# Two key and query stacks in turn, the sum term as a ninth channel of each piece, split by VectorE

**Trace summary.** How to read it: one execution, slowest core, us unless ns; L and a number is a source line. 1 busy time by engine, 2 the same in 40 slices (tenths; PEclk the granted TensorE clock), 3 DMA queues, 4 the chain that set the end, 5 groups by cost and what they waited for, 6 DMA issues and landing times.

```text
span 223.5 us, 5324 instructions
## 1 busy us (share of the span) xinstructions
PE 182.7 (82%) x1749; PEld 135.5 (61%) x1749; DVE 130.8 (59%) x490; ACT 136.9 (61%) x237; POOL 103.0 (46%) x162
## 2 busy tenths in 40 slices
PE   0277746997979696989899997897996999999980
PEld 0146312443434343444569995787895999999980
DVE  4579918082837373686723679855900576677751
ACT  2115966488888786898975484813140577777740
POOL 6751604733333423392434614578840155554552
PEclk9999995699999998899999999999999799999997
DMA  4700090848576766659700000032773343333100
GB/s 97 188 0 1 5 193 16 165 123 154 131 144 142 133 151 124 158 111 221 241 0 4 0 0 3 24 120 72 226 135 85 104 109 103 97 109 92 41 8 0
DMA packets 45307, 21.40 MB, mean 96 GB/s; under 512 B 32076, under 2 KB 43343, under 8 KB 45280
## 3 DMA queue, kind: packets, MB, share of 16 engines
q1 hardware_dynamic: 42480, 17.23, 34.5%
q0 software_dynamic: 1504, 3.17, 4.7%
q10 hardware_dynamic: 1296, 0.67, 1.4%
HBM read 9.36 MB, written 4.81 MB: 63 GB/s over the span
## 4 chain that ended last, share of the span: by engine, by line
PE 41%; DVE 17%; DMA 15%; POOL 13%; SPq 6%; issue 5%; POOLq 1%; ACT 1%; DVEq 0%; ACTq 0%
DMA arena<-stackB 11%; PE psum L1531 10%; PE psum L1540 9%; SPq L362 5%; PE psum L1247 5%; POOL slots L519 5%; POOL stackA L453 4%; PE psum L1234 2%; DMA slots<-rec,pos 2%; PE psum L1455 2%; POOL rr L424 2%; DVE bn L823 1%; DMA xin<-in_x 1%; PE psum L1298 1%; PE psum L1323 1%
## 5 line engine op out<-in xcount | busy, mean ns | idle before, releaser
L602 ACT ACTIVATE arena<-psum 128x1024 f32<-128x1024 f32 x64 | 63.6, 1029 | 8.1 <-PE psum L1234 7.6
L579 POOL DMA_INDIRECT out<-arena x23 | 22.6, 983 | 32.6 <-DVE arena L1191 32.6
L1247 PE MATMUL psum<-arena,vaug 128*32 128x256 f32 x512 | 36.2, 402 | 0.2 <-ACT oT L618 0.2
L1234 PE MATMUL psum<-arena 64*128 64x256 bf16 x256 | 24.3, 286 | 5.5 <-issue 2.8
L1540 PE MATMUL psum<-w2s,hj 128*128 x184 | 25.1, 280 | 0.6 <-ACT hj L762 0.6
L1180 DVE TENSOR_TENSOR hpre<-psum,b1j 128x512 f32<-128x512 f32 x23 | 15.9, 692 | 16.2 <-PE psum L1531 16.1
L1531 PE MATMUL psum<-tTj,w1j 128*128 128x128 f32 x184 | 25.3, 282 | 0.0
L1540 PEld LDWEIGHTS psum<-w2s,hj 128*128 128x128 f32 x184 | 23.0, 197 | 0.8 <-issue 0.8
L1531 PEld LDWEIGHTS psum<-tTj,w1j 128*128 128x128 f32 x184 | 23.2, 198 | 0.0
L453 POOL TENSOR_TENSOR stackA<-cf,ones 128x32 bf16<-128x32 f32 x7 | 9.3, 1331 | 29.5 <-DVE cf L888 29.5
L762 ACT ACTIVATE hj<-hpre 128x512 f32<-128x512 f32 x23 | 14.5, 630 | 13.0 <-DVE hpre L1180 13.0
(11 more groups left out here) (208 smaller groups left out, 350.3 us busy)
## 6 DMA issues: line engine op xcount, KB each, us to landing
arena<-slots SPq DMA_DIRECT2D x23, 129.0 KB, 2.1
w1s<-in_w SPq DMA_DIRECT2D x8, 256.0 KB, 3.4
w2s<-in_w SPq DMA_DIRECT2D x8, 256.0 KB, 3.5
xin<-in_x SPq DMA_DIRECT2D x1, 768.0 KB, 8.0
slots<-padrec SPq DMA_DIRECT2D x5, 129.0 KB, 4.3
slots<-padrec ACTq DMA_DIRECT2D x4, 129.0 KB, 3.9
b2b<-in_b SPq DMA_DIRECT2D x1, 512.0 KB, 5.8
out<-arena POOLq DMA_INDIRECT x23
```

Of the source, the lines that this page charges most:

```text
L579: pool.indirect_dma_start(out_rows, bass.IndirectOffsetOnAxis(ap=recj[:, j, IDENT:].bitcast(I32), axis=0), oj[:, j, :], None, bounds_check ...
L602: act.activation(expo[j % 4][:, :, :, :].rearrange("p t e n -> p t (e n)"), lg_view(j % 2), ACT.Exp).then_inc(s("exp_ready"), 1)
L1234: i = pe.matmul(logit_banks[j % 2][e][:, t * N:t * N + N], keysT[p][rows, t, j, :], qrysT[p][rows, :, j, :], start=True, stop=True)
L1247: i = pe.matmul(pv_bank[32 * jj:32 * jj + 32, half * N:half * N + N], vaug[p][:, t, 4 * g + jj, :], expo[(2 * g + jj // 2) % 4][:, jj % 2, ...
```

**Old kernel.**

| what | value |
|---|---|
| median of 3 runs | 223.26 us (222.84 to 224.73) |
| the profiled execution | 225.28 us, span 223.5 us |
| TensorE, ScalarE, VectorE, GpSimd busy | 182.7, 136.9, 130.8, 103.0 us |
| start of each split (`pieces`, L875) | 13.10, 21.95, 34.18, 46.05, 57.48, 68.94, 80.3, 91.9 us |
| one split in the loop, L875 to the end of L904 | 3.88 us |
| DMA arena<-stackB in the chain that ended last | 10.6% of the span |
| SyncE's queue at L362, and GpSimd at L453, in that chain | 4.8% and 3.9% |

**Task.**

```python
qk = (x @ Wqk).reshape(b, n, H, dh).transpose(0, 2, 1, 3)
v = (x @ Wv).reshape(b, n, H, dh).transpose(0, 2, 1, 3)
dot = jnp.einsum('bhnd,bhmd->bhnm', qk, qk)
q2 = jnp.sum(qk * qk, axis=-1)
logits = (2.0 * dot - q2[..., :, None] - q2[..., None, :]) / math.sqrt(dh)
attn = jax.nn.softmax(logits * tau, axis=-1)
out = jnp.einsum('bhnm,bhmd->bhnd', attn, v)
```

**Patch.** There are two stacks of each kind, used in turn by batch, and the split of batch n waits for the transposes of batch n-2 and no longer for those of n-1. A piece has nine channels, the eight of the key or query and the sum term, in places of ten columns; VectorE multiplies the sum into the ninth channel of `qx` and of `pf` and splits it with the others. `sum_pieces` on GpSimd and `first_sums` are gone. The ones stand beside the pieces in the ninth place of those that carry no sum. At the start four whole stacks are cleared, where two memsets cleared columns 48 to 63 of two.

```diff
-        ra = sb("ra", [P, T * H, DH])
+        ra = sb("ra", [P, T * H, EXT])            # EXT = DH + 1; PIECE = DH + 2; pf, rb, qx alike
-        stackA = sb("stackA", [P, T * H, SLOT], BF16)
-        stackB = sb("stackB", [P, T * H, SLOT], BF16)
+        stackA, stackB = [[x.rearrange("p (k c) -> p k c", c=SLOT) for x in
+                           (sb(f"stack{w}", [P, T * H * SLOT], BF16)[:, :],
+                            qrys_all[:, PAIRS * N + k * T * H * SLOT // 2:PAIRS * N + (k + 1) * T * H * SLOT // 2]
+                            .bitcast(BF16))]
+                           for k, w in enumerate("AB")]
...
                 sp.wait_ge(s("keys_ready"), n + 1)
-                sp.wait_ge(s("sums_ready"), n * 2 - 1)
                 ge(sp, s("logits_ready"), (n - 1) * 8)
                 sp.dma_start_transpose(keysT[n % 2].rearrange("p t j n -> p (t j) n"),
-                                       stackA[:, :, :].rearrange("p h c -> p (h c)"))\
+                                       stackA[n % 2].rearrange("p h c -> p (h c)"))\
...
             def pieces(n):
+                A, Bq = stackA[n % 2], stackB[n % 2]
+                slot = lambda m, k, w=DH: m[:, :, PIECE * k:PIECE * k + w]
                 dve.wait_ge(s("q_ready"), n + 1)
-                transposed(dve, "keys", n - 1)
-                transposed(dve, "qrys", n - 1)
+                transposed(dve, "keys", n - 2)
+                transposed(dve, "qrys", n - 2)
+                p8 = link.mark(dve.tensor_tensor(pf[:, :, 0:DH].rearrange("p (t h) d -> p t h d", t=T),
+                                                 q8.rearrange("p (t h) d -> p t h d", t=T),
+                                                 s2b[:, :, :].unsqueeze(1).broadcast_to([P, T, H, DH]), ALU.mult))
+                dve.wait_ge(s("sq_ready"), n + 1)
+                c = dve.reduce_sum(c0[:, :], sq[:, :, :].rearrange("p t (h d) -> p (t h) d", d=DH), AX_X)
+                c.then_inc(s("sum_ready"), 1)
+                dve.wait_ge(s("sum_ready"), n + 1)
+                neg = snegb[:, :, :].rearrange("p t h -> p (t h)").unsqueeze(2)
+                ca = link.mark(dve.tensor_tensor(qx[:, :, DH:EXT], c0[:, :].unsqueeze(2), neg, ALU.mult))
+                cb = link.mark(dve.tensor_tensor(pf[:, :, DH:EXT], c0[:, :].unsqueeze(2), neg, ALU.mult))
+                link.wait(ca)
+                a0 = link.mark(dve.tensor_copy(slot(A, 0, EXT), qx[:, :, :]))
+                link.wait(cb)
+                b0 = link.mark(dve.tensor_copy(slot(Bq, 3, EXT), pf[:, :, :]))
+                link.wait(a0)
+                a1 = link.mark(dve.tensor_tensor(ra[:, :, :], qx[:, :, :], slot(A, 0, EXT), ALU.subtract))
+                link.wait(b0)
+                b1 = link.mark(dve.tensor_tensor(rb[:, :, :], pf[:, :, :], slot(Bq, 3, EXT), ALU.subtract))
+                link.wait(a1)
+                a2 = link.mark(dve.tensor_copy(slot(A, 4, EXT), ra[:, :, :]))
+                link.wait(b1)
+                b2_ = link.mark(dve.tensor_copy(slot(Bq, 1, EXT), rb[:, :, :]))
+                link.wait(a2)
+                dve.tensor_tensor(slot(A, 5, EXT), ra[:, :, :], slot(A, 4, EXT), ALU.subtract)
+                dve.tensor_copy(A[:, :, PIECE:3 * PIECE].rearrange("p k (r d) -> p k r d", d=PIECE)[:, :, :, 0:DH],
+                                slot(A, 0).unsqueeze(2).broadcast_to([P, T * H, 2, DH]))
+                dve.tensor_copy(slot(A, 3), slot(A, 4)).then_inc(s("keys_ready"), 1)
+                link.wait(b2_)
+                dve.tensor_tensor(slot(Bq, 2, EXT), rb[:, :, :], slot(Bq, 1, EXT), ALU.subtract)
+                dve.tensor_copy(slot(Bq, 0), slot(Bq, 3))
+                dve.tensor_copy(slot(Bq, 5), slot(Bq, 3))
+                dve.tensor_copy(slot(Bq, 4), slot(Bq, 1)).then_inc(s("qrys_ready"), 1)
...
-            for buf in (stackA, stackB):
-                c = link.mark(dve.memset(buf[:, :, SUMCOL:SLOT], 0.0))
+            for buf in (*stackA, *stackB):
+                c = link.mark(dve.memset(buf, 0.0))
             link.wait(c)
-            dve.memset(stackA[:, :, SUMCOL + 3:SUMCOL + 9], 1.0)
-            dve.memset(stackB[:, :, SUMCOL:SUMCOL + 3], 1.0).then_inc(s("consts_ready"), 1)
+            for p in range(2):
+                for buf, one in ((stackA[p], (1, 2, 3)), (stackB[p], (0, 4, 5))):
+                    for k in one:
+                        c = link.mark(dve.memset(buf[:, :, PIECE * k + DH:PIECE * k + EXT], 1.0))
+            link.wait(c)
```

More of the change, by code:

```diff
@@ L39 @@
 SLOT = 64
-SUMCOL = 6 * DH
+EXT = DH + 1
+PIECE = DH + 2
 NEG = -1.0e30
@@ L133, in build @@
         hT = sb("hT", [P, N])
-        qs = sb("qs", [P, T, D])
+        qx = sb("qx", [P, T * H, EXT])
         vs = sb("vs", [P, T, D])
         sq = sb("sq", [P, T, D])
-        ra = sb("ra", [P, T * H, DH])
-        pf = sb("pf", [P, T * H, DH])
-        rb = sb("rb", [P, T * H, DH])
+        ra = sb("ra", [P, T * H, EXT])
+        pf = sb("pf", [P, T * H, EXT])
+        rb = sb("rb", [P, T * H, EXT])
         c0 = sb("c0", [P, T * H])
-        cf = sb("cf", [P, T * H])
-        rc = sb("rc", [P, T * H])
         ones = sb("ones", [P, T * H])
-        stackA = sb("stackA", [P, T * H, SLOT], BF16)
-        stackB = sb("stackB", [P, T * H, SLOT], BF16)
         arena = sb("arena", [P, 8 * T * N + 3 * PAIRS * N])
@@ L270, in build @@
                 "ln1_var ln1_scaled stack_fill keys_turned qrys_turned turned_act turned_dve",
-                "xn_ready xT_ready hT_ready qv_ready q_ready vs_ready v_ready sq_ready sum_ready sums_ready "
+                "xn_ready xT_ready hT_ready qv_ready q_ready vs_ready v_ready sq_ready sum_ready "
                 "keys_ready qrys_ready keysT_0 keysT_1 qrysT_0 qrysT_1 logits_ready exp_ready pv_done o_read "
@@ L288, in build @@
         block = ctx.enter_context(nc.Block())
+        q8 = qx[:, :, 0:DH]
         def steps(step):
@@ L359, in transpose_stacks @@
                 sp.wait_ge(s("keys_ready"), n + 1)
-                sp.wait_ge(s("sums_ready"), n * 2 - 1)
                 ge(sp, s("logits_ready"), (n - 1) * 8)
                 sp.dma_start_transpose(keysT[n % 2].rearrange("p t j n -> p (t j) n"),
-                                       stackA[:, :, :].rearrange("p h c -> p (h c)"))\
+                                       stackA[n % 2].rearrange("p h c -> p (h c)"))\
                     .then_inc(s(f"keysT_{n % 2}"), 16)
                 sp.wait_ge(s("qrys_ready"), n + 1)
-                sp.wait_ge(s("sums_ready"), n * 2)
                 sp.dma_start_transpose(qrysT[n % 2].rearrange("p t j n -> p (t j) n"),
-                                       stackB[:, :, :].rearrange("p h c -> p (h c)"))\
+                                       stackB[n % 2].rearrange("p h c -> p (h c)"))\
                     .then_inc(s(f"qrysT_{n % 2}"), 16)
@@ L449, in _ @@
             pool.memset(padrec[:, IDENT:REC].bitcast(I32), NOBODY).then_inc(s("pad_ready"), 1)
[L451 to L469, removed]
             def values(n, q):
@@ L483, in squares @@
                 ge(pool, s("sum_ready"), n)
-                pool.tensor_tensor(sq[:, :, :], qs[:, :, :], qs[:, :, :], ALU.mult).then_inc(s("sq_ready"), 1)
+                pool.tensor_tensor(sq[:, :, :].rearrange("p t (h d) -> p (t h) d", d=DH), q8, q8, ALU.mult)\
+                    .then_inc(s("sq_ready"), 1)
             rsqrts_of_ln1(1, 2 * T, 4 * T)
@@ L489, in _ @@
             squares(1)
-            sum_pieces(1)
             def rsqrt2(n, a, b_):
@@ L528, in step @@
                     squares(b + 2)
-                    sum_pieces(b + 2)
                 if b == 0:
@@ L532, in step @@
                 if b == B - 2:
-                    pool.wait_ge(s("consts_ready"), 8)
+                    pool.wait_ge(s("consts_ready"), 7)
                     rsqrt2(0, 0, UT)
@@ L594, in evac_qv @@
                 qv = qv_bank(n)[:, :].rearrange("p (t w d) -> p w t d", t=T, w=2)
-                act.activation(qs[:, :, :], qv[:, 0], ACT.Copy).then_inc(s("q_ready"), 1)
+                act.activation(q8.rearrange("p (t h) d -> p t h d", t=T), qv[:, 0].rearrange("p t (h d) -> p t h d", d=DH),
+                               ACT.Copy).then_inc(s("q_ready"), 1)
                 ge(act, s("v_ready"), n * 2)
@@ L856, in r2_at @@
                 return rr[:, 1, n * T + t:n * T + t + 1] if isinstance(n, int) else rr[:, 1, bass.ds(n * T + t, 1)]
[L858 to L868, removed]
@@ L879, in pieces @@
+                link.wait(cb)
+                b0 = link.mark(dve.tensor_copy(slot(Bq, 3, EXT), pf[:, :, :]))
                 link.wait(a0)
-                a1 = link.mark(dve.tensor_tensor(ra[:, :, :], q8, stackA[:, :, 0:8], ALU.subtract))
+                a1 = link.mark(dve.tensor_tensor(ra[:, :, :], qx[:, :, :], slot(A, 0, EXT), ALU.subtract))
                 link.wait(b0)
-                b1 = link.mark(dve.tensor_copy(stackB[:, :, 0:8], pf[:, :, :]))
-                dve.wait_ge(s("sq_ready"), n + 1)
@@ L884, in pieces @@
```

(20 more changed lines are left out.)

**Estimate beforehand.** VectorE's split, waiting for the last batch's transposes, was taken to delay normalisation, TensorE and ScalarE, which would bound the loop. Terms: 2.0 - 1.4 - 2.7 - 2.0 = -4.1 us, so 219.1 us, range 215.0 to 223.3.

**Outcome.** The kernel now needs 3.2% less time.

The changed kernel takes 216.88 us (median, 216.79 to 217.19), against 224.0 us of the kernel before in the same comparison: a ratio of 0.968, 95% interval 0.962 to 0.974. Its profiled execution took 216.9 us, with a span of 215.1 us. Some executions of one and the same kernel take over 1.5% longer than its fastest: the medians and ranges of times in this document count them, the ratios and their intervals leave them out.

The account below looks back on a forecast made before the run.

Parts of the forecast that it names:

- the earlier key transpose: First key transpose, issued at 26.55 us, can go soon after the key copies ending at 24.75 us: about 1.4 us gained.
- the split moved into the idle time: Batch after 34 us: split and normalisation move into 5.51 us of VectorE idle time, taking back 2.7 us of ScalarE's idle.
- Later batches: Four following batches: a wait of some 1 us goes, VectorE's split grows; 0.5 us gained each, 2 us in all.
- the longer split: VectorE's split in the four later batches grows from 3.9 us by perhaps 0.5 us: nine channels, second product, extra copy.
- The strongest adverse case: Nine wide, unaligned pieces make VectorE's split take 5.5 us: 0.6 us lost per batch, about 226 us.
- The start: Clearing four whole stacks takes about 4.3 us instead of 0.55, plus twelve small memsets: first statistics about 2 us later.

Follow-up runs that it names:

- the free start: The changed kernel with each stack written at the start in two memsets, ninth and tenth columns together as one 32-bit word: 215.43 us, ratio 0.956.

**Why the prediction was right in kind and in range, and small in size.**

**The main cause.** Forecast were 4.1 us less, 219.1 us in a range of 215.0 to 223.3; measured were 7.1 us less. VectorE split the keys and queries of batch 2 only once the DMA transposes of batch 1 had landed, 5.51 us of idle time, and that late split delayed the normalisation, TensorE and ScalarE; the splits of the next four batches waited 0.61 to 1.33 us in the same way. Two stacks remove this. With two stacks alone, and the sum term left on GpSimd, the kernel took 215.76 us, against 224.11 us of the kernel before beside it, and its last division came 8.51 us earlier; with the ninth channel alone and one stack it took 221.95 us and the last division came 2.23 us earlier; the change, with both, takes 216.88 us and its last division comes 6.56 us earlier. With a second stack for batch 2 alone the first division came 3.24 us earlier. On top of two stacks the ninth channel, as written, costs 1.95 us up to the last division, mostly by its dear start; by the medians it costs 1.1 us, within the spread of the two comparisons.

**First two batches.** The prediction took 1.4 us for the earlier key transpose and 2.7 us for the split moved into the idle time, 4.1 us together. From the first statistics to the first division the changed kernel is 5.37 us shorter. With two stacks alone it is 3.8 us, with the ninth channel alone, which lets the transpose leave early, 1.1 us, and the sum of 4.9 us is near what both give. The mechanism was right and both halves of it are real; the split's half, 2.7 us, was taken about 1 us too small. Whether a low clock added to it stays open: with dummy matmuls that held the clock at 1.00 from 30 to 40 us, the kernel before reached the first division at the same time, 44.49 against 44.56 us, but the clock then fell to 0.57 from 40 to 44 us.

**Later batches, the step that was most mis-sized.** The prediction took a wait of some 1 us away from each of four batches and put the longer split against it at 0.5 us, "which leaves 0.5 us each, 2 us in all". From first to last division the change gives 4.16 us: 0.30, 0.49, 1.04 and 2.52 us in the first four stretches, -0.19 us in the fifth and nothing after it. Two terms were mis-sized. The longer split costs 0.33 us in the first of these stretches and about 0.1 us in the others, not 0.5: with two stacks and the old split they take 10.62, 10.34, 10.33 and 10.33 us, with the change 10.95, 10.42, 10.42 and 10.43 us. The clock was no term at all. A batch that had waited 1.74 us on TensorE then ran its matmuls at a mean clock of 0.87 and took 12.95 us; TensorE's busy time of 11.19 against 9.66 us puts 1.5 us of that batch down to the clock, which is a reading of the rows and not the result of a run that kept the clock up there. It was no single accident: all three profiled kernels in which the later splits wait have such a batch, of 12.95 to 12.99 us, and none of the five others has. With the normalisation early, TensorE waits 0.75 us there, the granted clock stays at 1.00, and the batch takes 10.43 us. The Trainium skill's page "TensorE: Matmul & The Clock Gate", in its part on the HAM clock gate, says that the throttled level is the default and that activity releases it; the trace agrees, as both falls in the loop follow a TensorE wait, of 2.83 and 1.74 us. Not every such wait is followed by one: after 1.78 us, at 74 us, the clock stayed at 1.00.

The prediction also read this gain as that of two stacks. It is not theirs alone: with one stack and the ninth channel the later batches take 10.42 to 10.48 us too, and the splits up to 79 us wait for no DMA. The chain from split to landed transposes lost GpSimd's 1.8 us and so fits into a batch; without either it did not fit.

**The longer split.** It was put at 0.5 us more than 3.9 us. It takes 4.23 us, 0.35 us more. The strongest adverse case, pieces of nine that slow each operation until the split takes 5.5 us, did not come: the cast of 288 elements takes 0.32 us, that of 256 took 0.29 us. Its price of about 226 us does not follow from the prediction's own terms either: with a loss of 0.6 us in each of four batches in place of the gain they give 223.6 us.

**The start.** The prediction had 2.0 us; the first statistics start 2.97 us later. The four whole clears were sized well, 1.07 us from one start to the next, so 4.3 us. The twelve small memsets of 32 elements take 1.7 us, 0.145 us each; the prediction's terms without them (4.3 less 0.55 and less 2.10 us of idle time) give 1.65 us, so its 2.0 us left 0.35 us at most for them. That the start lies on the path is shown twice: with a clear that let the statistics start 0.78 us earlier the time fell by 0.64 us, and with one that let them start 2.79 us earlier the last division came 3.34 us earlier, though the whole time fell by only 1.45 us, in a comparison of its own.

**What was not forecast.** 1.8 of the 8.4 us of span come after the loop. The last scatter landed in 2.92 and not 3.86 us. Landings of 3.40 to 4.26 us stand in the other profiles with the sum term on GpSimd, of 3.12 to 4.17 us in those with the ninth channel, so this is taken as the spread of single executions. The other 0.82 us are no such spread. From the first expert matmul to the end it takes 51.6 to 51.8 us in all four profiled kernels with the sum term on GpSimd, each with a fall of the clock in the first expert tiles, and 50.8 to 50.9 us in all four with the ninth channel, none with a fall there. The edited lines do nothing in that stage; why the clock falls there with the one form and not with the other stays open.

**What to carry to other kernels.**

A wait that is short on average can be one long wait at the start of a pipeline and a short one in each later turn; price them apart. Here, with two stacks alone, one wait of 5.5 us gave back 3.8 us, and waits of 0.6 to 1.3 us in four batches gave back 4.8 us, of which the rows put 1.5 us down to the clock. Where two remedies shorten the same loop, as here (71.53 and 72.19 us with either, 72.13 us with both), the second gives nothing more in it, and only its price stays: undo each alone before keeping both. And price the setup of a second buffer by the path it stands on, with every small instruction in it.

**What the runs showed of the hardware.**

VectorE's memset of lone two-byte columns cost far more than its busy time: 192 of them cost 0.86 us from the end of the memset before to the end of their own (0.64 us idle and 0.22 us busy), 4.5 ns each, and 32 of them 0.145 us from start to start, 4.5 ns each. 192 lone 32-bit words took 0.22 us with no such gap. In the trace the price stands as idle time of which no releaser is known, before the memset. The Trainium skill's page "VectorE: DVE Perf Modes", section "Zero memsets can be issued as uint32 (trn2)", says that a memset takes one cycle per element whatever the dtype. The whole clears bear that out (1,024 words in 1.07 us); the lone two-byte columns do not, and the measurement decides.

TensorE's granted clock fell to 0.50 after waits of 2.83 us and of 1.74 us, and the matmuls that followed took nearly twice as long (2.08 against 1.13 us). After a wait of 1.78 us in the same loop it did not fall. Dummy matmuls in one wait kept the clock up there, and it fell after the next one. Nor do short waits rule it out: with the free start the clock was 0.50 from 25 to 27 us after waits of 0.41 and 1.01 us; a longer one, of 2.23 us, lay 6 us back. The record of the granted clock can also miss a slow stretch, as it did in the changed kernel before 30 us, where sixteen matmuls took 1.79 and not 1.07 us at a recorded 1.00: check it by the length of a matmul whose length at either level is known.
